# Softmax denominators as two fp32r products instead of one fp32 product, and VectorE's output rows moved, in a fused attention kernel

### What is the reference?

```python
def _L0(x, wq, bq, wk, bk, wv, bv):            # full attention over n = h*w = 4096 pixels
    xf = x.reshape(b, c, n)                    # b = 4, c = 256
    q = einsum('oc,bcn->bon', wq, xf) + bq     # 32 channels
    k = einsum('oc,bcn->bon', wk, xf) + bk     # 32 channels
    v = einsum('oc,bcn->bon', wv, xf) + bv     # 256 channels
    attn = softmax(einsum('bdi,bdj->bij', q, k), axis=-1)      # 4096 x 4096 per image
    return einsum('bcj,bij->bci', v, attn).reshape(b, c, h, w) + x

def _L1(x, ...):                               # x1, x2 = the two halves of the channels
    q_l, k_l, v_l = 3x3 convolutions of x1
    q_h = spectral_transform(x2); k_h, v_h = 3x3 convolutions of x2, stride 2
    attn = concat([upsample2x(channel_attn(q_h, k_h, v_h)), channel_attn(q_l, k_l, v_l)])
    return conv2d(attn, w_out, b_out)          # 1x1

x = _L1(_L0(x, ...), ...)
```

### Which lines change?

The denominator product per group of 512 queries is split. Before, it is one fp32 product on the bits of `sel` and `acc_p`. After, GpSimd rounds the sum to fp32r into the place of the group's queries (`z`), subtracts that from the sum, and rounds the rest into the same place; PE makes one fp32r product with each. The first stands ahead of `weigh(0)` of the next group, the second behind it (the one fp32 product stood behind it). The first addition of GpSimd no longer waits for PE's product.

The last group keeps its fp32 product, but behind its last tile instead of ahead of `weigh` of that tile. The four output steps move from after tiles 11, 13, 15, 17 to after 12, 13, 14, 15. The tiles with two maxima are 7, 11, 13, 17, 21, 25 instead of 5, 7, 9, 21, 23, 25. The pooling reductions in the last group (`average`) begin at tile 16 instead of 18. GpSimd waits for the last split product before it clears columns of `qk` for the second layer.

```diff
--- before.py
+++ after.py
@@ -98,11 +98,10 @@
 M_PER_IMAGE = 1 + (NCH - 1) * M_PER_GROUP + 1
 PAIRS = NCH * QT // 2
 MAX_TILES = 26
-MAX_AT = [(2 if t in (5, 7, 9, 21, 23, 25) else 1) if 0 < t <= MAX_TILES else 0 for t in range(NT)]
+MAX_AT = [(2 if t in (7, 11, 13, 17, 21, 25) else 1) if 0 < t <= MAX_TILES else 0 for t in range(NT)]
 POOL_TILES = tuple(range(7, 30, 2))
 NPT = len(POOL_TILES)
-RECIP_TILE, OUT_TILES = 6, (11, 13, 15, 17)
-TURN = OUT_TILES[-1] + 1
+RECIP_TILE, OUT_TILE = 6, 12
 
 
 def build(nc, x, weights, weights2, consts, brow, d_store, r_store, out):
@@ -217,8 +216,8 @@
         f_ready, f_free = sem("f_ready"), sem("f_free")
         s_ready, p_used, p_full, p_lo = (sem(n) for n in ("s_ready", "p_used", "p_full", "p_lo"))
         o_scaled, o_free = sem("o_scaled"), sem("o_free")
-        den_p, den_f, den_s, den_i = (
-            sem(n) for n in ("den_p", "den_f", "den_s", "den_i"))
+        den_p, den_f, den_s, den_hi, den_mm, den_lo, den_i = (
+            sem(n) for n in ("den_p", "den_f", "den_s", "den_hi", "den_mm", "den_lo", "den_i"))
         row_out, row_in, inv_out, inv_in = (sem(n) for n in ("row_out", "row_in", "inv_out", "inv_in"))
         grp = lambda b, g: b * (NCH - 1) + g
         used_all = lambda b: 4 + (b + 1) * (NCH * NT)
@@ -593,15 +592,19 @@
                     last = pe.matmul(o, vhi_t[:, t, ch], lo, start=False, stop=(t == NT - 1))
                 last.then_inc(p_used, 1)
 
-            def denominators(b, g):
-
-                pe.wait_ge(den_s, grp(b, g) + 1)
-                pe.wait_ge(m_free, m_base(b, g) + NT + 2)
-                pe.matmul(ps[:, 6, :], f(sel[:, :]), acc_p, start=True, stop=True).then_inc(m_ready, 1)
+            def denominators(b, g, part):
+
+                z = q_st[:, bass.ds(g * CHUNK, CHUNK)]
+                if part == 0:
+                    pe.wait_ge(den_hi, grp(b, g) + 1)
+                    pe.wait_ge(m_free, m_base(b, g) + NT + 2)
+                    pe.matmul(ps[:, 6, :], sel[:, :], z, start=True, stop=False).then_inc(den_mm, 1)
+                else:
+                    pe.wait_ge(den_lo, grp(b, g) + 1)
+                    pe.matmul(ps[:, 6, :], sel[:, :], z, start=False, stop=True).then_inc(m_ready, 1)
 
             def last_denominators(b):
 
-                pe.wait_ge(p_lo, b * (NCH * NT) + NCH * NT + 2)
                 pe.wait_ge(m_free, b * M_PER_IMAGE + M_PER_IMAGE)
                 pe.matmul(ps[:, 7, :], f(sel[:, :]), acc_z, start=True, stop=True).then_inc(m_ready, 1)
 
@@ -626,13 +629,12 @@
                         if t + 2 == NT:
                             pe.wait_ge(m_free, m0 + NT + 1 + 2)
                         scores(g + 1, t + 2 - NT, n0 + NT)
-                    if last_group and t == NT - 1:
-                        last_denominators(b)
                     weigh(t, n, bank)
                 if not last_group:
                     scores(g + 1, 2, n0 + NT)
+                    denominators(b, g, 0)
                     weigh(0, n + 1, 2 - bank, b * (2 * NCH) + 2 * g + 1)
-                    denominators(b, g)
+                    denominators(b, g, 1)
 
             def half_conv(o, w0, c, taps):
 
@@ -789,6 +791,7 @@
                     attend(b, 2 * g2 + 1, 2)
                 attend(b, NCH - 2, 0)
                 attend(b, NCH - 1, 2, True)
+                last_denominators(b)
 
                 pe.wait_ge(u_lo, 6 * (U_P // U_STEP))
                 apart(pe)
@@ -1272,8 +1275,8 @@
                         minus_maxima()
                     if t == MAX_TILES + 2:
                         maxima_rows(g + 1, m0 + NT, 7)
-                if last_group and 18 <= t < 25:
-                    average(b, t - 18)
+                if last_group and 16 <= t < 23:
+                    average(b, t - 16)
                 if t + 2 < NT:
                     low(t + 2, n, ALL if last_group else MINE)
                 elif not last_group:
@@ -1318,17 +1321,17 @@
 
             def attend(b, g, bank, next_last=False):
 
-                for t in range(TURN, NT):
+                for t in range(OUT_TILE + 4, NT):
                     tile(b, g, t, False, next_last)
                 tile_0 = (b * NCH + g + 1, ALL if next_last else MINE)
                 low(2, *tile_0)
                 output_rows(b, g, bank, 0)
-                for t in range(1, TURN):
+                for t in range(1, OUT_TILE + 4):
                     tile(b, g + 1, t, next_last)
                     if t == RECIP_TILE:
                         output_rows(b, g, bank, 5)
-                    if t in OUT_TILES:
-                        output_rows(b, g, bank, OUT_TILES.index(t) + 1)
+                    if t >= OUT_TILE:
+                        output_rows(b, g, bank, t - OUT_TILE + 1)
 
             heads = lambda z: z.rearrange("p (a c) -> p a c", c=P // 8)
 
@@ -1555,13 +1558,13 @@
                 value_rows_lo(b, NCH - 1, 1, 3)
                 for t in range(1, 3):
                     low(t, b * NCH, MINE)
-                for t in range(1, TURN):
+                for t in range(1, OUT_TILE + 4):
                     tile(b, 0, t)
                 with dve.Fori(0, NCH // 2 - 1) as g2:
                     attend(b, 2 * g2, 0)
                     attend(b, 2 * g2 + 1, 2)
                 attend(b, NCH - 2, 0, True)
-                for t in range(TURN, NT - 2):
+                for t in range(OUT_TILE + 4, NT - 2):
                     tile(b, NCH - 1, t, True)
                 last_output_rows(b)
 
@@ -1745,7 +1748,6 @@
                 pool.wait_ge(p_lo, n * NT + t + 3)
                 if k == 0:
                     apart(pool)
-                    pool.wait_ge(m_ready, b * M_PER_IMAGE + g * M_PER_GROUP + 1)
                     pool.tensor_tensor(acc_p, hi, lo, ALU.add).then_inc(den_p, 1)
                 else:
                     apart(pool)
@@ -1757,10 +1759,22 @@
             def sum_group(b, g):
 
                 n = b * NCH + g
+                z = q_st[:, bass.ds(g * CHUNK, CHUNK)]
                 pool.wait_ge(p_lo, n * NT + NT + 2)
                 apart(pool)
                 pool.wait_ge(den_p, grp(b, g) * NPT + NPT)
                 pool.tensor_tensor(acc_p, acc_p, acc_z, ALU.add).then_inc(den_s, 1)
+                pool.wait_ge(den_s, 2 * grp(b, g) + 1)
+                apart(pool)
+                pool.tensor_copy(z, acc_p).then_inc(den_hi, 1)
+                pool.wait_ge(den_hi, grp(b, g) + 1)
+                apart(pool)
+                pool.tensor_tensor(acc_p, acc_p, f(z), ALU.subtract).then_inc(den_s, 1)
+                pool.wait_ge(den_s, 2 * grp(b, g) + 2)
+                apart(pool)
+                pool.wait_ge(den_mm, grp(b, g) + 1)
+                apart(pool)
+                pool.tensor_copy(z, acc_p).then_inc(den_lo, 1)
 
             def sums(b, g, queries=True, weights=False):
 
@@ -1882,6 +1896,9 @@
                         after = ((7 * NT, 7 * NT), (7 * NT + 14, 7 * NT + 26))[w][h]
                         pool.wait_ge(s_ready, b * (NCH * NT) + after)
                         apart(pool)
+                        if (w, h) == (0, 1):
+                            pool.wait_ge(m_ready, m_base(b, NCH - 2) + M_PER_GROUP)
+                            apart(pool)
                         zero_edges(w, h)
                         transform(b, w, h, stage[:, STG:STG + T_SC] if w == 0 else image[:, 0:T_SC])
                 pool.wait_ge(p_used, used_all(b))
```

### What did one profiled run look like?

The page is one execution under the profiler, slowest core; times in us unless marked ns, Lnnn a source line. Parts: engine busy times, 40 slices in busy tenths (PEclk is TensorE's granted clock), DMA queues, the critical chain, the costliest instruction groups (busy, mean ns, idle before and its releaser), DMA issues.

```text
span 2806.0 us, 44882 instructions
## 1 busy us (share of the span) xinstructions
PE 2762.4 (98%) x13896; PEld 2291.9 (82%) x13896; DVE 2456.3 (88%) x4004; ACT 1519.3 (54%) x2727; POOL 1404.1 (50%) x1403
## 2 busy tenths in 40 slices
PE   9999999999999999999999999999999999999999
PEld 8787787798888777779887777787988877778897
DVE  8899999887889999988788998998878999898887
ACT  5555555534655555553465555555346555555534
POOL 3777776460355555546035555564603555546350
PEclk9999999999999999999999999999999999999999
DMA  3200000100300000010120000001012000000101
GB/s 91 85 9 9 13 8 5 60 1 22 111 5 5 4 4 4 5 60 1 45 87 5 5 4 4 4 5 60 1 66 67 5 5 4 4 4 7 57 1 61
DMA packets 37261, 70.19 MB, mean 25 GB/s; under 512 B 11198, under 2 KB 13504, under 8 KB 35804
## 3 DMA queue, kind: packets, MB, share of 16 engines
q1 hardware_dynamic: 37084, 68.09, 7.7%
HBM read 44.17 MB, written 20.76 MB: 23 GB/s over the span
## 4 chain that ended last, share of the span: by engine, by line
PE 84%; DVE 10%; issue 2%; ACT 2%; POOL 1%; DVEq 0%; ACTq 0%; POOLq 0%
PE ps L592 16%; PE ps L591 16%; PE ps L593 16%; PE ps L447 8%; PE ps L454 7%; PE ps L435 6%; PE ps L437 6%; PE ps L436 6%; DVE vlo L1157 1%; DVE mx L1195 1%; DVE ring L1157 1%; PE ps L600 1%; PE ps L461 1%; DVE qk L1157 1%; DVE acc L1185 0%
## 5 line engine op out<-in xcount | busy, mean ns | idle before, releaser
L1006 ACT ACTIVATE ring<-ps 128x512 fp32r<-128x512 f32 x1024 | 613.3, 599 | 819.7 <-PE ps L447 808.4
L592 PE MATMUL ps<-ring,vlo 128*128 128x512 f32 x2048 | 810.3, 396 | 0.0
L591 PE MATMUL ps<-ring,vhi 128*128 128x512 f32 x2048 | 809.8, 395 | 0.0
L593 PE MATMUL ps<-ring,vhi 128*128 128x512 f32 x2048 | 808.4, 395 | 0.0
L1157 DVE TENSOR_TENSOR ring<-ps,ring 128x512 fp32r<-128x512 f32 (+1 forms) x1080 | 730.6, 676 | 47.4 <-ACT ring L1037 24.8
L1190 DVE TENSOR_REDUCE mx<-ps 128x1 f32<-128x512 f32 x896 | 596.0, 681 | 15.3 <-issue 7.9
L1007 ACT ACTIVATE ps<-ps 128x512 f32<-128x512 f32 x1024 | 607.2, 593 | 0.0
L1753 POOL TENSOR_TENSOR stage<-stage,ring 128x512 f32<-128x512 f32 x308 | 397.0, 1289 | 321.2 <-DVE ring L1157 319.9
L1185 DVE TENSOR_TENSOR acc<-ps,acc 128x512 f32<-128x512 f32 x624 | 430.2, 689 | 112.4 <-ACT ps L1007 111.1
L591 PEld LDWEIGHTS ps<-ring,vhi 128*128 128x128 f32 x2048 | 387.0, 189 | 89.9 <-issue 1.9
L593 PEld LDWEIGHTS ps<-ring,vhi 128*128 128x128 f32 x2048 | 384.3, 188 | 92.7
(11 more groups left out here) (258 smaller groups left out, 4282.6 us busy)
## 6 DMA issues: line engine op xcount, KB each, us to landing
image<-x SPq DMA_DIRECT2D x32, 512.0 KB, 4.6
out<-stage SPq DMA_DIRECT2D x64, 256.0 KB, 3.5
vhi<-d_store SPq DMA_DIRECT2D x4, 1888.0 KB, 7.2
vlo<-d_store SPq DMA_DIRECT2D x4, 1888.0 KB, 11.8
stage<-r_store SPq DMA_DIRECT2D x28, 256.0 KB, 3.9
qk<-qk SPq DMA_DIRECT2D x48, 64.0 KB, 1.9
stage<-weights SPq DMA_DIRECT2D x4, 472.0 KB, 3.5
d_store<-whi SPq DMA_DIRECT2D x1, 1888.0 KB, 6.0
```

The costliest lines, as they stand in the source:

```text
L591: pe.matmul(o, vhi_t[:, t, ch], hi, start=(t == 0), stop=False)
L592: pe.matmul(o, vlo_t[:, t, ch], hi, start=False, stop=False)
L593: last = pe.matmul(o, vhi_t[:, t, ch], lo, start=False, stop=(t == NT - 1))
L1006: act.activation(prob[:, (t + 2) % 4, 0, :], ps[:, 4 + t % 2, :], ACT.Exp)
```

### How fast was the old version?

| | |
|---|---|
| median of 3 runs | 2806.72 us (2804.83 to 2807.84) |
| profiled execution | 2807.84 us, span 2806.0 us |
| PE busy | 2762.4 us (98%) |
| PE weight load busy | 2291.9 us (82%) |
| VectorE (DVE) busy | 2456.3 us (88%) |
| ScalarE (ACT) busy | 1519.3 us (54%) |
| GpSimd (POOL) busy | 1404.1 us (50%) |
| chain that ended last | PE 84%, DVE 10%, issue 2%, ACT 2%, POOL 1% |

### Faster or slower?

Slower: a run takes 2.7% more time than it did.

The changed kernel takes 2881.98 us (2879.45 to 2883.66, 4 runs) against 2807.28 us before, ratio 1.0267 with a 95% interval of 1.0249 to 1.0285: 75 us slower. PE makes as many products as before (13896), but has a smaller share of the chain that ended last.

The account below looks back on a forecast made before the run. TensorE was taken to set the pace where the change acts; 2806.7 us before + 28 for VectorE's schedule + 3 for denominators in the first image = about 2838 us, range 2808 to 2860, slower 0.84.

Parts of the forecast that it names:

- VectorE's schedule: Tiles 14 and 17: maxima products wait for reductions behind output steps, about 1.2 us per group, 34 us, taken as 28.
- the count of groups: VectorE's output and maxima stalls were taken to occur in 28 groups, 34 us in all.
- the discount: VectorE's stalls: some of the 34 us may hide in idle time that couldn't be placed, so 28 us taken.
- the denominators as net zero: Denominator products: two fp32r products save 0.39 us per group, waits for GpSimd's halves give back about 0.4.
- 3 us in the first image: Denominators in the first image, where GpSimd also prepares weights: some 3 us worse.
- The saving: Denominators on PE: 0.86 us fp32 product becomes two fp32r products, 0.47 us, saving 0.39 us per group.
- the last group: End of each image: the last group's denominator product moves behind the last tile, under 1 us per image.
- The strongest other side: Whole kernel: VectorE has play after tile 10, GpSimd's halves come in time, 11 us saved, 2796 us; faster given 0.10.

### Why was the prediction wrong?

The prediction was slower, 2838 us with a range of 2808 to 2860; the kernel took 2882. The direction was right, the size was not: 31 us forecast, 75 measured. 28 of the 31 us were put down to VectorE's schedule and 3 to the denominators.

**The main cause.** The time went into stops of PE, which sets the pace at 60.74 us per group of queries. VectorE's new schedule is the larger part: put alone into the kernel before, it took 2849.5 us, 43 more. The split denominators alone took 2840.6 us, 34 more. Together 77, against 75 measured. The prediction missed some 31 us of the denominators and some 15 of the schedule.

**Right: where VectorE's schedule would stop PE, and how long without a loop turn.** The prediction said that tile 14's maxima product would wait for a reduction behind an output step, and tile 17's second product likewise, 1.2 us per group. With VectorE's schedule alone a group without a turn of the loop is 1.30 us longer: 0.36 us ahead of tile 14's product, 0.76 at tile 17, and some 0.1 behind each. Neither half of the move does it: the output steps alone took 2810.0 us, the double maxima alone 2813.6, and each made such a group 0.27 us longer. In the kernel before, VectorE was done with a low half only about 0.7 us ahead of the maxima product of the same tile (390.72 and 391.41 in one group). Up to tile 16 the output steps add one operation of 0.6 us and the double maxima two, while PE gets two products more (0.47 us): each alone nearly fits the margin, both together don't, and what comes on top of it PE waits out. The waits are shown; this account of the margin is argued from the order of the operations.

**Wrong: the count of groups and the loop turn; the discount was luck.** The prediction counted 28 groups, but the stops stand in 24: the first group of an image has no outputs ahead of it, and the last makes no maxima. 24 x 1.30 is 31 us, not 34. It then took off 6 us for play of VectorE that it couldn't place. Nothing was hidden by such play, as the stops came out a little longer than forecast; that the 28 us it used come near 31 is luck. It also read only groups without a turn of VectorE's loop, and so missed the fall of the clock. The turn left VectorE idle for 1.3 to 1.6 us in the changed kernel. In the kernel before it stood behind tile 17, where it cost PE about 1.3 us in tile 20; the change put it behind tile 15, where it fell into the wait at tile 17, and PE stopped for 2.1 to 2.4 us at once. Stops of the same length were followed by it or not (2.14, 2.15 and 2.22 us with, 2.12, 2.14 and 2.22 us without), so what decides between them stays open. Groups with a turn took 64.6 to 64.7 us without the fall and 66.1 to 66.4 with it, 1.6 us more. The changed kernel with the turn put back behind tile 17 had stops of 0.8 and 1.0 us, no such fall, and took 2873.9 us, 8 less: as much as five falls of 1.6 us. In the Trainium skill, "TensorE: Matmul & The Clock Gate", Part 1: The HAM clock gate, the array's clock is 1.2 GHz by default, and activity releases it to 2.4 GHz. The trace agrees as far as it goes: the granted clock was 0.50 or 1.00, and in these groups the fall came only behind the long stop. The same part gives 426.7 ns between starts for 512 columns at the lower level; the traces show 0.43 us.

**Wrong: the denominators as net zero.** This is the step that failed in kind. The prediction said that the two fp32r products save 0.39 us per group and that waiting for GpSimd gives 0.4 back; its only cost was 3 us in the first image, where GpSimd also prepares weights. No run shows these 3 us: with the split alone, a group without a turn took 61.54 us in the first image and 61.57 in the others. The saving was sized well: with only the high half left, PE needed 0.58 us less per group than before, close to 0.86 - 0.235 = 0.62. The waits were not: PE stopped 0.44 us on average for the first half and 0.59 for the second, and 0.10 and 0.17 us were lost in the start behind them, 1.3 us in all, so with the split alone a group got 0.82 us longer (1.22 with a turn of VectorE's loop). The prediction added GpSimd's durations end to end (sum 1.30, copy 0.61, subtraction 1.30, copy 0.61) and put the halves at 2.0 and 4.0 us after the start of the sum. PE's products started 2.1 to 2.3 and 4.5 to 4.9 us after it. Between two dependent GpSimd instructions 0.17 to 0.27 us pass (0.48 in two cases), 0.6 to 0.8 us for the three hand-overs in all but two groups, and PE had no room for either half: in one group it was free for them 1.8 and 4.0 us after the start of the sum. That it is the chain and not the products is shown by the run in which GpSimd makes only the high half and PE takes it behind the first tile: no wait, 2798.3 us, where both halves took 2840.6.

**Wrong in size: the last group.** The prediction gave "under 1 us per image" to the last denominator product behind the last tile. The kernel with the high half alone also has that move. It saves 24 x 0.57 = 13.6 us within the images and, for the four other groups, 2.3 more by the same 0.57, but only 8.6 in all, so some 7 us are lost outside, 1.8 per image; the split with both halves gives the same 7 us (34 - 23 within images - 4 for the other groups). The traces with the split have PE waiting 1.2 us per image for VectorE in the second layer, 4.8 us against 0.8 before. The move was not run alone, GpSimd's new wait in the last group and the end of the kernel are in the same figure, and so is one more stretch at half clock in the second layer (three with the high half alone, two before; an image with one takes some 1.5 us longer there). So the cause of these 7 us stays open. The prediction's sum had no term for this move.

**The strongest other side** that the prediction named, 2796 us, asked for enough play in VectorE and for GpSimd's halves in time. Neither held. With the high half alone, which leaves out the low half of the precision, the kernel took 2798.3 us: the time was to be had when the GpSimd work fitted.

### What carries over to other kernels?

Before you put work of a slower engine between two steps of the pace-setter, list for each hand-over when it is needed and when it is there, and add the gap between dependent instructions to every link of the chain; read it from the trace of the same engine, not from durations alone. When you move several steps of a nearly full engine, add up its operations over the tiles between two points where it is caught up: two moves that added 0.27 us each to a group when made alone added 1.30 together. Look also at where loops turn, since such a turn is an idle spell that can fall on top of a wait, and here PE, after stops of over 2 us, was soon at half clock in 11 of 16 cases.

### What did the runs show of the hardware?

- Dependent instructions on GpSimd with a semaphore between them stood 0.17 to 0.27 us apart, end to start, in 82 of 84 cases and 0.48 in two (1.30 us sum, 0.61 us copy, 1.30 us subtraction of 128x512).
- The turn of VectorE's loop left it idle for 1.30 us in the group shown, 1.3 to 1.6 in all 8 of the changed kernel (11.0 us by the profile's waits, all with the releaser "issue"). In the kernel before it was 1.8 to 2.0 us, of which a part may be a wait for PE.
- Stops of PE of 2.1 to 2.4 us were followed by a fall of the granted clock to 0.50 in 5 of 8 cases in the changed kernel and 6 of 8 with VectorE's schedule alone; stops of 0.8 to 1.0 us in the same place by none. A stretch held seven or eight products 0.43 us apart (3.0 to 3.4 us). In the changed kernel it began 0.8 to 1.5 us after PE had started again, with the schedule alone between the end of the stop and 1.4 us after it.
- An fp32 product of 128x512 took 0.86 us by its row, and an fp32r product in its place made a group 0.58 us shorter; fp32r products start 0.235 us apart. In the Trainium skill, "FP8 and Floating Point Precision", TensorE Precision Notes, true fp32 takes four passes through the array; an estimate by that page, with the 0.235 us of this trace for a pass, is 4 x 0.235 = 0.94 us, and the trace shows 0.86.
